# Second attention of a four-layer kernel: ScalarE's copies and VectorE's steps in another order, exponentials of two heads in one tile

**Profiler page.** How to read it: one execution, slowest core, us unless ns; L and a number is a source line. 1 busy time by engine, 2 the same in 40 slices (tenths; PEclk the granted TensorE clock), 3 DMA queues, 4 the chain that set the end, 5 groups by cost and what they waited for, 6 DMA issues and landing times. The chain is left out here.

```text
span 3056.5 us, 47850 instructions
## 1 busy us (share of the span) xinstructions
PE 2664.6 (87%) x14848; PEld 1499.0 (49%) x14848; DVE 2142.3 (70%) x3946; ACT 1628.9 (53%) x2716; POOL 387.3 (13%) x511
## 2 busy tenths in 40 slices
PE   4888888887765899999999999999999988999998
PEld 2111111114543455555555555555555547888888
DVE  6999999996666877777778778778777652322222
ACT  2899999995211444544544544445445434444443
POOL 0000000002332221121221211211212100000000
PEclk7899999999888899999999999999999988999999
DMA  5311111100000000000000000000000010000000
GB/s 158 79 32 32 31 31 31 31 0 2 7 8 22 31 18 19 10 19 19 10 19 19 10 19 19 10 19 10 19 19 10 10 45 19 8 4 5 5 4 8
DMA packets 37992, 66.49 MB, mean 22 GB/s; under 512 B 4957, under 2 KB 22502, under 8 KB 37386
## 3 DMA queue, kind: packets, MB, share of 16 engines
q1 hardware_dynamic: 37898, 65.24, 7.5%
HBM read 37.70 MB, written 10.49 MB: 16 GB/s over the span
## 5 line engine op out<-in xcount | busy, mean ns | idle before, releaser
L357 DVE TENSOR_REDUCE s_neg_max<-s_scores 128x1 f32<-128x1024 f32 x512 | 597.5, 1214 | 35.5 <-PE s_scores L298 28.5
L382 ACT ACTIVATE s_exps<-s_scores,s_neg_max 128x1024 f32<-128x1024 f32 x512 | 568.8, 1113 | 58.6 <-DVE s_neg_max L357 54.7
L1189 ACT ACTIVATE s_exps<-s_scoresT 128x512 f32<-128x512 f32 (+3 forms) x640 | 285.3, 471 | 418.1 <-PE s_scoresT L1080 162.5
L1268 DVE TENSOR_REDUCE s_max<-s_scores 128x1 f32<-128x132 f32 (+7 forms) x512 | 373.5, 755 | 78.7 <-PE s_scores L1050 59.2
L1076 PE MATMUL s_scoresT<-s_q,s_kHH 128*128 128x512 f32 (+3 forms) x768 | 342.6, 446 | 68.4 <-ACT s_exp_sum L1189 67.2
L298 PE MATMUL s_scores<-s_q_stack,s_k_stack 96*128 96x512 bf16 x1024 | 314.1, 393 | 86.2 <-ACT s_exps L382 49.6
L1309 DVE TENSOR_TENSOR s_exp_sum<-s_exp_sum,s_exps 128x512 f32<-128x512 f32 (+4 forms) x768 | 322.4, 463 | 9.4 <-PE s_outT L1097 7.4
L1552 ACT ACTIVATE s_hT<-s_ps_h,s_b 128x512 f32<-128x512 f32 x288 | 192.9, 688 | 226.3 <-PE s_ps_h L1485 225.3
L1076 PEld LDWEIGHTS s_scoresT<-s_q,s_kHH 128*128 128x128 f32 x768 | 151.4, 197 | 308.9 <-issue 146.3
L312 PE MATMUL s_post_acc<-s_exps,s_v_scaled 128*32 128x512 f32 x2048 | 276.0, 612 | 22.5 <-ACT post L372 21.8
L1097 PE MATMUL s_outT<-s_exps,s_v 128*64 128x512 f32 (+3 forms) x1280 | 291.0, 490 | 0.0
(11 more groups left out here) (196 smaller groups left out, 4065.0 us busy)
## 6 DMA issues: line engine op xcount, KB each, us to landing
s_h_batch<-hT SPq DMA_DIRECT2D x32, 512.0 KB, 3.3
s_q_stack<-q_parts SPq DMA_DIRECT2D x48, 192.0 KB
s_k_stack<-k_parts SPq DMA_DIRECT2D x48, 192.0 KB
s_w<-qkv_wT SPq DMA_DIRECT2D x32, 192.0 KB, 2.4
k_parts<-s_qk_parts SPq DMA_DIRECT2D x40, 128.0 KB, 2.4
q_parts<-s_qk_parts SPq DMA_DIRECT2D x24, 128.0 KB, 2.4
s_w<-w1T SPq DMA_DIRECT2D x1, 2304.0 KB, 8.8
s_w<-w2T SPq DMA_DIRECT2D x1, 2304.0 KB
```

The source lines that it names most:

```text
L357: nc.vector.tensor_reduce(nm[:, u % RING, h:h + 1], ps[n % RING][:], AX, ALU.max, negate=True).then_inc(max_ready, 1)
L382: nc.scalar.activation(e[:, u % RING, h, :], ps[n % RING][:], ACT.Exp, bias=nm[:, u % RING, h:h + 1], accum_out=den[:, u % RING, h:h + 1]) ...
L1189: nc.scalar.activation(out[:, 0:n_q], stp[r][:, 0:n_q], ACT.Exp, scale=SCALE).then_inc(st_free, 1)
L1268: last = nc.vector.tensor_reduce(dst, src, AX, ALU.max)
```

**Starting point.**

| | before |
|---|---|
| median of 3 runs | 3061.53 us (3049.29 to 3068.11) |
| profiled execution, its own time | 3058.29 us |
| span of its trace | 3056.5 us |
| TensorE matmul busy | 2664.6 us (87%) |
| TensorE weight load busy (overlaps matmuls) | 1499.0 us (49%) |
| VectorE busy | 2142.3 us (70%) |
| ScalarE busy | 1628.9 us (53%) |
| GpSimd busy | 387.3 us (13%) |
| mean granted clock of TensorE | 0.948 |

**Reference program.**

```python
def _L1_attn_ref(x, norm_weight, w_qkv, w_out, persist_mem):
    h = rms_norm(x, norm_weight)
    q, k, v = jnp.split(h @ w_qkv.T, 3, axis=-1)
    q, k, v = (split_heads(q), split_heads(k), split_heads(v))
    q = apply_rope(q)
    k = apply_rope(k)
    k = jnp.concatenate([pm, k], axis=2)          # pm: persist_mem, 4 keys of each head
    v = jnp.concatenate([pm, v], axis=2)
    scores = jnp.einsum('bhid,bhjd->bhij', q, k) * scale
    scores = jnp.where(causal, scores, jnp.finfo(scores.dtype).min)
    attn = jax.nn.softmax(scores, axis=-1)
    out = jnp.einsum('bhij,bhjd->bhid', attn, v)
    return out.transpose(0, 2, 1, 3).reshape(b, n, heads * dim_head) @ w_out.T
```

**Patch.** ScalarE takes the first block's exponentials ahead of all copies of a turn, puts the second reciprocal exponential of the pair before that (`reciprocals(1, ...)`) behind them, and spreads the eight copies over `m` = 0 to 6 (two of them at `m` = 2). VectorE takes the low part of q (`q_low`) at `m` = 1, the normalisation and the output addition of the older pair one step later, and at `m` = 12 the last maxima ahead of the addition. TensorE makes the transpose of head 1's maxima at `m` = 13 behind that step's `pv` instead of ahead of it, and the older pair's output projection at `m` = 3 instead of 2. The exponentials of both heads lie in one tile `[128, 2, 512]`, likewise the sums, and one instruction adds both heads.

```diff
--- before.py
+++ after.py
...
@@ -829,12 +828,12 @@
 
     SCORES_AT = {3: [(0, 0)], 4: [(0, 1), (0, 2)], 5: [(0, 3)], 6: [(0, 4)], 7: [(0, 5)],
                  8: [(1, 0)], 9: [(1, 1), (1, 2)], 10: [(1, 3)], 11: [(1, 4)], 12: [(1, 5)]}
-    LOW_AT = {0: 0, 6: 1}
+    LOW_AT = {1: 0, 6: 1}
     QK_AT = {1: 0, 2: 1}
-    TURN_AT = (10, 13)
-
-    SUMS_AT, NORM_AT, OUT_AT = 7, (9, 0), (11, 2)
-    STACKS_AT = {-1: [(0, 0), (0, 1)], 0: [(1, 1)], 1: [(0, 2)], 2: [(1, 0)], 3: [(1, 2)], 4: [(0, 3)], 5: [(1, 3)]}
+    TURN_AT, LAST_MAX_AT = (10, 13), 12
+
+    SUMS_AT, NORM_AT, OUT_AT = 7, (9, 1), (11, 3)
+    STACKS_AT = {0: [(0, 0)], 1: [(0, 1)], 2: [(1, 1), (0, 2)], 3: [(1, 0)], 4: [(1, 2)], 5: [(0, 3)], 6: [(1, 3)]}
     STACK_NO = {piece: k + 1 for k, piece in enumerate(x for m in sorted(STACKS_AT) for x in STACKS_AT[m])}
 
     SIN_AT, ROPE_AT = 6, (7, 13)
@@ -864,8 +863,8 @@
         v = two("v", [P, NI + 1, 2, HD1])
         pm32, pmp = sb("pm32", [P, H1, NPM]), sb("pm_parts", [P, H1, 2, NPM], F32R)
         pmv = sb("pm_v_all", [NPM, H1, HD1])
-        e = [[sb(f"exps{h}{n}", [P, CH]) for n in range(EB)] for h in range(2)]
-        esum = [[sb(f"exp_sum{h}{c}", [P, CH]) for c in range(2)] for h in range(2)]
+        e = [sb(f"exps{n}", [P, 2, CH]) for n in range(EB)]
+        esum = [sb(f"exp_sum{c}", [P, 2, CH]) for c in range(2)]
         m8, pm8 = two("max_", [P, NI]), two("pm_max", [P, len(APART)])
         mt = two("max_rows", [NI, P], F32R)
         rec, ones, oT = two("recip", [P, CH]), sb("ones", [P, HD1]), two("oT", [P, CH])
@@ -1092,7 +1091,7 @@
                 if j == 0:
                     wait_if(pe, oT_done, n * 2 + c - 1)
                 n_q = qs.stop - qs.start
-                e_of = esum[h][c] if j == 0 else e[h][RANK[m] % EB]
+                e_of = (esum[c] if j == 0 else e[RANK[m] % EB])[:, h, :]
                 tail = j == LAST_OF[c]
                 last = nc.tensor.matmul(po[c][rows(h), qs], v[p][:, j, h, :], e_of[:, 0:n_q], start=(j == 0), stop=not tail,
                                         skip_group_check=True)
@@ -1106,7 +1105,7 @@
                 pe.wait_ge(add_done, n * NA + LAST_ADD[c] + 1)
                 s, _ = st_use()
                 for h in range(2):
-                    last = nc.tensor.matmul(s[rows(h), 0:CH], ones[:], esum[h][c][:], start=True, stop=True, skip_group_check=True)
+                    last = nc.tensor.matmul(s[rows(h), 0:CH], ones[:], esum[c][:, h, :], start=True, stop=True, skip_group_check=True)
                 last.then_inc(st_full, 1)
 
             def proj_out(n, c):
@@ -1135,11 +1134,13 @@
                         sums(before, 0)
                     if before is not None and m == OUT_AT[0]:
                         proj_out(before, 0)
-                    if n is not None and m in TURN_AT:
-                        max_turn(n, TURN_AT.index(m))
+                    if n is not None and m == TURN_AT[0]:
+                        max_turn(n, 0)
                     for h in range(2):
                         if before is not None and m >= 2:
                             pv(before, 1 - p, h, m - 2, uses[m - 2, h])
+                    if n is not None and m == TURN_AT[1]:
+                        max_turn(n, 1)
                 if ahead is not None:
                     proj_v(ahead, 1 - p)
                 if before is not None:
@@ -1175,18 +1176,19 @@
                 n_q = qs.stop - qs.start
                 if j == 0:
                     wait_if(act, oT_done, n * 2 + c - 1)
-                    out = esum[h][c]
+                    out = esum[c][:, h, :]
                 else:
 
                     earlier = [q for q in range(RANK[m]) if q % EB == RANK[m] % EB]
                     past, back = (n, earlier[-1]) if earlier else (n - 1, max(q for q in range(NR) if q % EB == RANK[m] % EB))
                     there = BLOCK_OF[back]
                     wait_if(act, pv_done, past * 2 * NB + 2 * there + h + 1)
-                    wait_if(act, add_done, past * NA + max(ADD_OF.get((there, h, tail), 0) for tail in range(2)) + 1)
-                    out = e[h][RANK[m] % EB]
+                    wait_if(act, add_done, past * NA + max(ADD_OF.get((there, tail), 0) for tail in range(2)) + 1)
+                    out = e[RANK[m] % EB][:, h, :]
                 if j == LAST_OF[c]:
                     n_q += NPM
                 nc.scalar.activation(out[:, 0:n_q], stp[r][:, 0:n_q], ACT.Exp, scale=SCALE).then_inc(st_free, 1)
+                return use
 
             def max_rows(n, h):
                 use, r = st.next()
@@ -1194,24 +1196,30 @@
                 wait_if(act, m_row[h], n * 16)
                 nc.scalar.activation(mt[h][:], stp[r][0:NI, 0:P], ACT.Copy, scale=-1.0).then_inc(st_free, 1)
 
-            def reciprocals(n, c):
-
+            def logarithms(n, c):
                 use, r = st.next()
                 act.wait_ge(st_full, use + 1)
                 wait_if(act, oT_done, n * 2 + c - 1)
                 nc.scalar.activation(rec[c][:], stp[r][:], ACT.Ln).then_inc(st_free, 1)
+                return use
+
+            def reciprocals(c, use):
+
                 act.wait_ge(st_free, use + 1)
                 nc.scalar.activation(rec[c][:], rec[c][:], ACT.Exp, scale=-1.0).then_inc(rec_done, 1)
 
             act.preload_act_table_set("natural_log_exp_and_others")
 
             def body(n, p, before, ahead):
-                for m in range(-1, NB):
-                    if before is not None and m >= 0:
+                for m in range(NB):
+                    if before is not None:
                         for h in range(2):
-                            exps(before, h, m)
+                            use = exps(before, h, m)
+                    if m == 0 and second(before) is not None:
+
+                        reciprocals(1, use)
                     if before is not None and m == SUMS_AT:
-                        reciprocals(before, 0)
+                        reciprocals(0, logarithms(before, 0))
                     if n is not None:
                         for h, part in STACKS_AT.get(m, ()):
                             stacks(n, p, h, part)
@@ -1220,7 +1228,9 @@
                 if n is not None:
                     max_rows(n, 1)
                 if before is not None:
-                    reciprocals(before, 1)
+                    use = logarithms(before, 1)
+                if n is None:
+                    reciprocals(1, use)
 
             pairs(act, body, (st,))
 
@@ -1296,17 +1306,16 @@
                     return
                 n_q = qs.stop - qs.start
                 for tail in range(2 if j == LAST_OF[c] else 1):
-                    for h in range(2):
-                        count = n * NA + ADD_OF[m, h, tail]
-                        dve.wait_ge(st_free, uses[m, h] + 1)
-
-                        if j > 1 or tail:
-                            dve.wait_ge(add_done, count - 1)
-                        else:
-                            dve.wait_ge(pv_done, n * 2 * NB + 2 * (m - 1) + h + 1)
-                        to = slice(CH - NPM, CH) if tail else qs
-                        of = slice(n_q, n_q + NPM) if tail else slice(0, n_q)
-                        nc.vector.tensor_tensor(esum[h][c][:, to], esum[h][c][:, to], e[h][RANK[m] % EB][:, of], ALU.add).then_inc(add_done, 1)
+                    count = n * NA + ADD_OF[m, tail]
+                    dve.wait_ge(st_free, uses[m, 1] + 1)
+
+                    if j > 1 or tail:
+                        dve.wait_ge(add_done, count)
+                    else:
+                        dve.wait_ge(pv_done, n * 2 * NB + 2 * (m - 1) + 2)
+                    to = slice(CH - NPM, CH) if tail else qs
+                    of = slice(n_q, n_q + NPM) if tail else slice(0, n_q)
+                    nc.vector.tensor_tensor(esum[c][:, :, to], esum[c][:, :, to], e[RANK[m] % EB][:, :, of], ALU.add).then_inc(add_done, 1)
 
             def body(n, p, before, ahead):
                 uses = {}
@@ -1318,13 +1327,15 @@
                                 uses[m, h] = st.next()[0]
                         if m == SUMS_AT:
                             st.next()
-                        if m >= 2:
+                        if m >= 2 and m != LAST_MAX_AT:
                             add(before, m - 2, uses)
                     if n is not None and m in LOW_AT:
                         q_low(n, p, LOW_AT[m])
                     if n is not None:
                         for h, u in SCORES_AT.get(m, ()):
                             maxima(n, p, h, u)
+                    if before is not None and m == LAST_MAX_AT:
+                        add(before, m - 2, uses)
                     if ahead is not None and m in QK_AT:
                         k_use = rotate(ahead, QK_AT[m])
                     if ahead is not None and m == SIN_AT:
```

(5 more changed lines are left out.)

**Predicted.** TensorE was taken to bound each turn of the second attention. Per turn 2.2 + 1.7 + 1.0 - 0.6 = 4.3 us, times 29 = 125 us, gave 2936 us, 8 times in 10 between 2900 and 2985.

**Effect.** Change in run time: -4.0%.

| | before | after |
|---|---|---|
| median time | 3062.57 us (4 runs, 3049.29 to 3068.11) | 2939.61 us (4 runs, 2937.57 to 2941.12) |
| profiled execution, its own time | 3058.29 us | 2938.65 us |
| span of its trace | 3056.5 us | 2936.8 us |
| TensorE matmul busy | 2664.6 us (87%) | 2639.7 us (90%) |
| VectorE busy | 2142.3 us (70%) | 2151.1 us (73%) |

The ratio of the times is 0.9597 (95% interval 0.9578 to 0.9617): 123 us less.

What follows compares the result with a forecast made beforehand.

Steps and rivals of the forecast that it cites:

- TensorE is the bound, and these two waits are its idle time: Second attention: TensorE matmuls fill 43.83 of a turn's 47.28 us; it idles at the turn's opening and near its end.
- 2.2 us less 0.6 us of small new waits for the opening: Turn's opening: exponentials ahead of ScalarE's copies remove TensorE's 2.23 us idle time, less 0.6 us allowed for new waits.
- 1.0 us for the end: Turn's end: last value products, now ahead of the transpose of head 1's maxima, fill TensorE's 1.0 us wait for VectorE.
- The clock, 1.7 us in each turn, put down to the opening's gap: Right after the opening's gap, granted clock 0.53 for 3.60 us; removing the gap was to save 1.7 us a turn.
- the sum of 125 us: Whole second attention: 4.3 us saved a turn, counted for 29 of 32 turns, 125 us in total.
- The merged additions give nothing: VectorE's additions of both heads: merging saves a little on VectorE, which isn't the bound, so nothing on the path.
- Each later copy still ends before TensorE comes to what reads it: ScalarE's copies moved behind exponentials: by measured lengths each ends in time, also where two follow the third block's exponentials.
- The way to a slower time: Copies reach TensorE's first untransposed scores 2.5 us late; about 1 us more a turn, 3090 us; over 1% slower: 0.04.

**Why the prediction was right in its total and off in its parts.**

The main cause: TensorE bounds a turn of the second attention (one pair of heads), and the change takes away both places where it waited in each turn. One is the opening, 2.2 us behind ScalarE's two copies; the other is the end, 1.0 us behind VectorE's last maxima. With TensorE's granted clock at 1.00, its full speed, a turn goes from 45.57 to 42.61 us; the clock, below 1.00 in 19 of 29 full turns before and in none after, gives 1.04 us a turn more. 29 x 4.00 = 116 us of the 119.7 us by which the profiled span became shorter; the median went from 3062.57 to 2939.61 us, and 2936 us was forecast.

- **TensorE is the bound, and these two waits are its idle time: right.** With either undone the time rises. With the opening as before (ScalarE's copies first, and VectorE's steps that go with them) the changed kernel took 2999.74 us, and with the end as before 3035.69 us. At clock 1.00 the two are additive: a turn takes 45.57 us with both waits, 43.84 with the end's alone, 44.33 with the opening's alone and 42.61 with neither, so the opening is worth 1.73 or 1.72 us and the end 1.23 or 1.24.
- **2.2 us less 0.6 us of small new waits for the opening: right in size.** 1.73 us were measured against 1.6. The allowance was needed: matmul busy time at clock 1.00 is 42.29 us in a turn after, and 42.13 before, and 0.31 us of idle time stay.
- **1.0 us for the end: a little low.** 1.24 us at clock 1.00.
- **The clock, 1.7 us in each turn, put down to the opening's gap: this is the step that failed.** It was read from one turn, in which the clock fell to 0.53 right behind the 2.23 us gap. Over all turns it is 1.04 us: 1.6 us in the mean of the 19 turns below 1.00, and nothing in the 10 of 29 that ran at 1.00 all through. The place was read rightly, as 17 of the 19 stretches at half clock before the change begin during that gap or up to 1.7 us behind it. But the place doesn't tell which gap has to go. With the 2.2 us at the opening alone the clock was below 1.00 in 2 of 29 turns and cost 0.15 us a turn; with the 1.0 us at the end alone it was below in 24 of 29 and cost 1.85 us, with a stretch at half clock that began about 2 us after that wait had ended in the turn looked at. So taking away the opening's gap alone gave nothing back by the clock. That the total came out is in part luck: the overestimate, 0.66 us a turn or 19 us, was offset by 0.24 us a turn more at the end and 0.13 at the opening (11 us together), by 3.6 us of the spans outside the 29 turns and by 3.3 us that the medians differ more than the profiled spans; so the sum of 125 us came within 2 us of the 123 measured.
- **The merged additions give nothing: right.** Alone they gave a ratio of 0.999 (0.9975 to 1.0005).
- **"Each later copy still ends before TensorE comes to what reads it": right, as no wait for a copy is in the list of TensorE's waits after; but ScalarE's order alone isn't the whole gain.** With the low part of q, VectorE's normalisation and the output projection left one step earlier, TensorE waits up to 1.2 us at that projection and the kernel took 2957.48 us. The prediction gave these moves no price; they keep 17.9 us of the gain.
- **The way to a slower time, copies that come too late for TensorE's first untransposed scores, didn't come:** no wait of its matmuls there is among its waits after.

Because of the clock the parts don't add up in time, though they do at clock 1.00. From 3060.05 us (merged additions alone) the new opening alone gives 24 us, to 3035.69; the new end alone gives 60 us, to 2999.74; both give 120 us. Of the 36 us that belong to neither, 29 x (1.85 + 0.15 - 1.12) = 26 us are the clock's: it costs 1.85 us a turn with the end's wait alone, 0.15 with the opening's alone, but 1.12 with both and nothing with neither. The other 10 us lie outside these 29 turns.

The page "TensorE: Matmul & The Clock Gate" of the Trainium skill, in its section "A second HAM failure mode: psum-queue depth-cycling", tells of another kernel, in which TensorE idles for short moments between groups of matmuls so often that the clock swings between its two levels. These traces agree that short idles can do it: waits of 0.6 and 1.0 us at the end of a turn, once in 43 to 46 us, are followed by stretches at 0.50 in 14 to 24 of 29 turns.

What stays open is why the wait at the end lowers the clock and the longer one at the opening, when it is alone, mostly doesn't. With the transpose between the value products the wait was 0.6 us and 15 of 29 turns were below 1.00; with TensorE's new order and a wait of 1.0 us, 14; with the old order and 1.0 us, 24; with a wait of 1.1 us at the output projection instead, none. So the length of the wait alone doesn't decide it. The order of the matmuls around it may have a part, but VectorE's order and the length of a turn (43.84 us at clock 1.00 in the old order, 43.61 in the new) differ between these runs too, and no run separates them. Turns of one kernel with the same instructions and the same waits differ as well, 19 below 1.00 and 10 not before the change, and no run shows what decides between them.

**What to carry to other kernels.**

Where one engine bounds a loop, read its own waits turn by turn, and ask of each which instruction of another engine's fixed order stands ahead of the one that is waited for; moving copies that are needed later behind the exponentials was free here, as long as the other engine's steps behind them moved too. Price a lower clock from all turns of the loop, not from one. Where the clock falls in a trace doesn't tell which gap to remove; runs with each gap alone do: here the short wait by itself cost more in clock (1.85 us a turn) than in waiting (1.23 us), though in the kernel with both gaps most stretches began at the longer one. Two such waits can be worth more taken away together (120 us) than one by one (24 and 60 us).

**What the runs showed of the hardware that was not expected.**

A wait of TensorE of 1.0 us cost up to 1.85 us a turn by the clock, one of 2.2 us elsewhere in the turn 0.15 us, and one of 1.1 us at the output projection nothing. The stretch at half clock can begin after the wait, in work without a gap: about 2 us after it in a turn of the changed kernel with only the order at the end of a turn put back.

VectorE's merged addition of 128x776 elements takes 0.95 us at one place of the turn and 1.89 us at another, where GpSimd's subtractions and products run beside it (timeline of VectorE and GpSimd after the change):

```profile
1798.99 0.95 DVE L1318 TENSOR_TENSOR s_exp_sum<-s_exp_sum,s_exps 128x776 f32<-128x776 f32 x1
...
1818.79 1.89 DVE L1318 TENSOR_TENSOR s_exp_sum<-s_exp_sum,s_exps 128x776 f32<-128x776 f32 x1
1820.01 2.90 POOL L1380 TENSOR_TENSOR s_t_sin<-s_t_sin,s_rope 128x1024 f32<-128x1024 f32 x1 [0.16 <-POOL s_kL L1391]
```

GpSimd had begun its subtraction at 1817.48 us, for 2.37 us, and its product, 2.37 us in the kernel before, took 2.90 here. "GPSIMD Engine Reference" of the Trainium skill, section "1. Specifications", has GpSimd share its SBUF interfaces with VectorE, with contention where a VectorE instruction has two SBUF inputs, as these additions have; the trace agrees, with 1.89 us against 0.95. No run took GpSimd's work away, so the cause is not shown by an experiment. It would explain how the additions can be fewer and take 345.3 us in all, against 322.4 us before; in the two runs with merged additions and the opening as before they took 298.8 and 299.0 us.
